# A vision-tower kernel: reordered first loads, three tiles' patch statistics on ScalarE, earlier spectral products, second normalisation by ScalarE and whole groups

## The chip, the cores and the metric

One core of a Trainium2 chip runs the whole program. The metric is the device time in microseconds of one execution, and the median of several executions is compared. All times inside the kernel come from one profiled execution; its span runs from the first to the last instruction.

## The reference

The program computes one block of a vision tower for 32 images of 3x96x96. In short:

```python
p = patches of 16x16x3                     # (32, 36, 768)
h = layernorm(p) * w1 + b1
h = h @ W + b                              # (32, 36, 192)
h = layernorm(h) * w2 + b2
h = concat(cls, h) + pos                   # (32, 37, 192): L = 37, D = 192
u = layernorm(h)
K = sum_n coef * exp(dA * l)               # state space kernel, from A, B, C, delta
h = h + ifft(fft(u) * fft(K))[:37]         # a causal convolution along the 37 rows
x = layernorm(h)
scores = sigmoid(x @ gate.T)               # 16 experts, each takes its 148 best rows
y  = scatter_add(score * (silu(x Wg) * (x Wu)) Wd)   # routed experts
out = h + y + (silu(x Wsg) * (x Wsu)) Wsd            # and a shared one
```

## The kernel before

**Tiles.** Three images of 37 rows make a tile of 111 rows, with one more row for the convolution (`TP` = 112 partitions). There are `NT` = 11 tiles, t = 0 to 10. They go in `GROUPS` of 4, 4 and 3 tiles through the embedding, and in 6 `PAIRS` of 2 (the last of 1) through the convolution. All five engines run hand-ordered programs, and each instruction waits on named semaphores; an engine works strictly in the order in which its block is written, so that order sets everything below.

**Stages, up to the router.**

1. *Loads.* SP issues (lines 301 to 323) the state space inputs `ssm`, then `W` and the layer norm vector `vec`, then the patches row by row (`xtok`, five pieces `XK` of 2, 2, 4, 1 and 2 tiles) and transposed (`xT`, three groups) in turns, then the DFT matrices `dft` and the shared expert `wsh`. ScalarE's queue issues the constants `cst`, `csti`, then `tok` and the gate weights `gws` (lines 507 to 510). Once the statistics of all 11 tiles are done (`stats1`), SP loads the first two experts into `ring` (lines 325 to 328), since the patches lay there.
2. *First layer norm.* VectorE's `patch_stats` (line 666) takes mean and variance of each patch row of 768 numbers: two `bn_stats` and one `bn_aggr` per tile, then one addition of epsilon for the group. It runs for tiles 0-1, 2-3, 4-7 and, at line 756, for 8-10. GpSimd's `inv_std(0, ...)` turns the variance into 1/std by a power of -0.5 (line 378). The norm itself is folded into the product: TensorE sums the rows of W (`csum`, lines 957 to 961, through ScalarE at line 527), VectorE scales and centres W (line 723), TensorE multiplies (line 969), and VectorE's `embedded(g)` (line 689) scales the product by 1/std and adds a bias into `h`, then takes the statistics of `h` by `stats(a, b, 1, ...)`.
3. *The convolution kernel.* ScalarE and VectorE make powers of exponentials (lines 518 to 534, 737 to 753), GpSimd a coefficient (`co`, lines 400 to 409), VectorE combines them (lines 758 to 767), TensorE sums over the 64 states (line 981), ScalarE copies the sums to SBUF (`K7`, line 546), SP stores them to DRAM and loads them back in another layout (`k3d`, `KL`, lines 330 to 335), TensorE transforms them (line 1030), and ScalarE copies the spectrum to `KF` (lines 552, 553), which raises `kf_done`.
4. *Second layer norm.* VectorE's `tokens(g)` (line 700) runs one instruction a tile twice: (h - mean) * w2 (line 705), then, when GpSimd has 1/std (`rs2`), h * (1/std) + bp (line 710), and then the statistics of the third norm, `stats(a, b, 2, ...)`.
5. *Third layer norm.* GpSimd makes 1/std and -mean/std (`nm`, line 384); ScalarE's `normalise(2, ...)` (line 536) writes u = h * rs + nm.
6. *Convolution, by pairs q.* TensorE's `forward(q)` (line 985), VectorE's `products(q)` with the spectrum (two instructions, lines 784 and 786), GpSimd's `spectrum(q)` (two additions, lines 425 and 427), TensorE's `inverse(q)` (line 1000), VectorE's `add_y(q)` (line 789): h += y, then `stats(a, b, 3, ...)`. GpSimd's `inv_std(3, ...)` and ScalarE's `normalise(3, ...)` make x; TensorE's `channels(q)` (line 1014) transposes it.
7. *Router.* `scores(c)` (line 1045) multiplies x by the gate weights `gw8`; its first call waits for `pool_const`, which GpSimd raises at the end of six copies of constants (`bo`, `gw8`, `trib`, `idb`, `iota2` and a part of `R`, lines 437 to 446). These stand in GpSimd's program behind the whole convolution.

From there on (rounds of a threshold search, shared expert, 16 routed experts) nothing is changed.

**VectorE's order** in the stretch that the change touches is: `patch_stats` of tiles 0-3, W, `fractions`, `patch_stats` of 4-7, `embedded(0)`, powers (lines 749, 753), `patch_stats` of 8-10, lines 758 to 767, `embedded(1)`, `tokens(0)`, `embedded(2)`, `tokens(1)`, `tokens(2)`, wait for `kf_done`, `products(0)`, `products(1)`, then `add_y(q)` and `products(q + 2)` in turns.

## Time and profile before

| what | us |
|---|---|
| median of 3 executions | 321.08 |
| lowest and highest | 318.59 and 321.58 |
| the profiled execution itself | 318.81 |
| its span, first to last instruction | 316.8 |
| TensorE busy | 263.0 (83%) |
| VectorE busy | 185.8 (59%) |
| GpSimd busy | 140.9 (44%) |
| ScalarE busy | 110.1 (35%) |
| mean granted TensorE clock | 0.915 of full |

The profiled execution is 2.27 us below the median of the three and lies at their lower end, and 2.0 us of it are outside its span. The rows below give the start in us from the start of the span. In a row of the timeline neighbouring instructions of one line are merged, and xN is their count (for matmuls, four passes for a float32 product). The bracket says how long the engine sat idle ahead of the row and what released it.

### The profile page before, as it was taken

To read this page: it belongs to the slowest core of one execution; us is meant where nothing else is said; L and a number is where in the kernel's file an instruction comes from. 1 tells how busy PE (TensorE), PEld (TensorE's weight loads), DVE (VectorE), ACT (ScalarE), POOL (GpSimd) and SP (SyncE) were. 2 spreads that over 40 slices of the span, in tenths; PEclk is the share of its full clock that TensorE was granted. 3 is DMA by queue.
4 is the path that set the end of the run, shared out by engine and by line. 5 is a ranking of instruction groups with operands and counts; after the bars stand their busy time and mean duration, and the time that the engine had idled before them with its cause. 6 is when DMAs were issued, how large, how long until landed. Compare 5 with 4: busy or idle time off the path is not lost.

```text
span 316.8 us, 5473 instructions
## 1 busy us (share of the span) xinstructions
PE 263.0 (83%) x2125; PEld 214.2 (68%) x2125; DVE 185.8 (59%) x411; ACT 110.1 (35%) x198; POOL 140.9 (44%) x145
## 2 busy tenths in 40 slices
PE   0769925569678998867899999999999999999970
PEld 0768925224345443756698899988988988989960
DVE  1499999985951788366475665444445344445430
ACT  2994003241343443001143334423334433334410
POOL 4023741264770634005435884663355654442342
PEclk9999975557957999789999999999999999999996
DMA  8999656000120000001364657756577666567111
GB/s 229 278 294 323 207 190 259 8 0 0 51 68 4 0 0 0 3 25 42 93 217 154 180 197 252 233 145 177 208 252 253 203 178 182 196 249 238 16 14 14
DMA packets 17142, 44.63 MB, mean 141 GB/s; under 512 B 2810, under 2 KB 10708, under 8 KB 15076
## 3 DMA queue, kind: packets, MB, share of 16 engines
q1 hardware_dynamic: 12468, 40.08, 36.7%
q0 software_dynamic: 4096, 3.64, 7.8%
q10 hardware_dynamic: 560, 0.67, 0.7%
q8 instruction: 12, 0.20, 0.2%
q14 instruction: 6, 0.05, 0.0%
HBM read 40.67 MB, written 3.71 MB: 140 GB/s over the span
## 4 chain that ended last, share of the span: by engine, by line
PE 64%; DVE 24%; DMA 4%; issue 3%; POOL 2%; ACT 1%; SPq 1%; POOLq 1%; DVEq 0%; ACTq 0%
PE fw L1177 10%; PE fw L1184 9%; PE fw L1179 8%; PE bank L1198 6%; PE bank L1200 5%; PE bank L1199 5%; DMA ring<-in_xtok 4%; PE bank L1168 4%; DVE st L680 3%; DVE st L670 3%; PE bank L1128 2%; DVE RA L854 2%; PE fw L1075 2%; PE fw L1073 2%; PE bank L1010 2%
## 5 line engine op out<-in xcount | busy, mean ns | idle before, releaser
L482 POOL DMA_INDIRECT out<-co,idn x32 | 47.0, 1467 | 64.9 <-DMA out<-co,idn 34.9
L473 POOL DMA_INDIRECT co<-x3d,idm x32 | 40.5, 1264 | 30.9 <-DVE scs L873 18.6
L894 DVE TENSOR_TENSOR conv<-conv,fw 128x444 f32<-128x444 f32 x32 | 19.8, 617 | 53.0 <-ACT conv L607 53.0
L1198 PE MATMUL bank<-dhi,hhi 128*84 128x192 f32 x180 | 45.9, 255 | 0.1
L1200 PE MATMUL bank<-dhi,hlo 128*84 128x192 f32 x180 | 45.3, 252 | 0.0
L1199 PE MATMUL bank<-dlo,hhi 128*84 128x192 f32 x180 | 45.2, 251 | 0.0
L1177 PE MATMUL fw<-conv,ring 128*128 128x148 f32 x192 | 43.1, 306 | 0.6 <-ACT conv L602 0.6
L1179 PE MATMUL fw<-conv,ring 128*128 128x148 f32 x192 | 39.8, 289 | 0.0
L378 POOL TENSOR_TENSOR rs<-ve,half 112x4 f32<-112x4 f32 (+3 forms) x15 | 15.6, 1039 | 46.3 <-DVE ve L687 26.8
L607 ACT ACTIVATE conv<-fw 128x444 f32<-128x444 f32 x32 | 17.3, 542 | 51.7 <-PE fw L1186 51.7
L1184 PE MATMUL fw<-conv,ring 64*128 64x148 f32 x192 | 32.6, 303 | 0.0
L1186 PE MATMUL fw<-conv,ring 64*128 64x148 f32 x192 | 32.6, 303 | 0.0
L1177 PEld LDWEIGHTS fw<-conv,ring 128*128 128x128 f32 x192 | 29.7, 189 | 4.0 <-issue 2.3
L907 DVE TENSOR_TENSOR hlo<-conv,hhi 128x444 fp32r<-128x444 f32 x32 | 19.9, 621 | 18.6 <-ACT hhi L614 18.6
L1179 PEld LDWEIGHTS fw<-conv,ring 128*128 128x128 f32 x192 | 30.3, 190 | 0.0
L1198 PEld LDWEIGHTS bank<-dhi,hhi 128*84 128x84 f32 x180 | 27.3, 152 | 2.7 <-issue 2.4
L1184 PEld LDWEIGHTS fw<-conv,ring 64*128 64x128 f32 x192 | 25.5, 186 | 4.9 <-issue 4.9
L1199 PEld LDWEIGHTS bank<-dlo,hhi 128*84 128x84 f32 x180 | 27.3, 152 | 0.0
L1200 PEld LDWEIGHTS bank<-dhi,hlo 128*84 128x84 f32 x180 | 27.2, 151 | 0.0
L614 ACT ACTIVATE hhi<-conv 128x444 fp32r<-128x444 f32 x32 | 18.4, 574 | 22.0 <-DVE conv L894 22.0
L1186 PEld LDWEIGHTS fw<-conv,ring 64*128 64x128 f32 x192 | 25.5, 186 | 0.0
L913 DVE TENSOR_TENSOR dlo<-ring,dhi 128x1152 fp32r<-128x1152 f32 x16 | 21.7, 1356 | 5.2 <-ACT dhi L620 5.2
(185 smaller groups left out, 501.5 us busy)
## 6 DMA issues: line engine op xcount, KB each, us to landing
ring<-in_Wexp SPq DMA_DIRECT2D x16, 1152.0 KB, 5.6
ring<-in_Wexp SPq DMA_DIRECT2D x16, 576.0 KB, 7.1
RA<-in_xT SPq DMA_DIRECT2D x2, 1344.0 KB, 18.1
ring<-in_xtok SPq DMA_DIRECT2D x2, 672.0 KB, 10.6
ring<-in_xtok SPq DMA_DIRECT2D x1, 1344.0 KB, 19.4
RA<-in_xT SPq DMA_DIRECT2D x1, 1008.0 KB, 20.9
wsh<-in_Wsh SPq DMA_DIRECT2D x1, 864.0 KB, 16.4
x3d<-u SPq DMA_DIRECT2D x5, 168.0 KB, 2.1
```

What stands on the lines that cost most here:

```text
L473: g_.indirect_dma_start(out=xg[0:n, e % 2, hf, :], out_offset=None, in_=x3d, in_offset=row_list(idm[0:n, e, hf:hf + 1])).then_inc(gath[e % ...
L482: g_.indirect_dma_start(out=out_rows, out_offset=row_list(idn[0:n, e, hf:hf + 1]), in_=ob[0:n, e % 2, hf, :], in_offset=None, compute_op=A ...
L894: v.tensor_tensor(hT[:, k, 3 * hf:3 * hf + 3, :].rearrange("p f c -> p (f c)"), sg[:, hf, :], bank[2 * hf + 1][:, 0:3 * CAP], ALU.mult).th ...
L907: v.tensor_tensor(hlo[:, k, c], hT[:, k, 3 * hf:3 * hf + 3, :].rearrange("p f c -> p (f c)"), hhi[:, k, c].bitcast(F32), ALU.subtract).the ...
L913: v.tensor_tensor(dlo[:, k, :], ring[:, k, WD:WLEN], dhi[:, k, :].bitcast(F32), ALU.subtract).then_inc(s["dlo_done"], 1)
L1177: t_.matmul(G[:, c], w[:, WG + a:WG + a + P], xgT[:, k, 0, :], start=(f == 0), stop=False, skip_group_check=True)
L1179: t_.matmul(U[:, c], w[:, WU + a:WU + a + P], xgT[:, k, 1, :], start=(f == 0), stop=False, skip_group_check=True)
L1184: t_.matmul(G[:, c], w[D2:P, a:a + P], xgT[D2:P, k, 1, :], start=False, stop=(f == 2), skip_group_check=True)
L1186: mm = t_.matmul(U[:, c], w[0:D2, a:a + P], xgT[0:D2, k, 0, :], start=False, stop=(f == 2), skip_group_check=True)
L1198: t_.matmul(o, hhi[:, k, c], dhi[:, k, w], start=(f == 0), stop=False)
L1199: t_.matmul(o, hhi[:, k, c], dlo[:, k, w], start=False, stop=False)
L1200: mm = t_.matmul(o, hlo[:, k, c], dhi[:, k, w], start=False, stop=(f == FT - 1))
```

## The change

- SP loads the first patches (tiles 0-1) ahead of `vec` and `W`, which go in this order. ScalarE's queue loads the first 24 columns of `cst` by themselves; the columns of the constants are reordered for that (`C_OFF` first), and ScalarE waits for this small piece alone.
- `patch_stats(8, NT)` goes from VectorE. ScalarE takes these three tiles' statistics: three `Identity` with an accumulator (minus the mean) and three `Square` with an accumulator, after its `Sin`. GpSimd makes variance plus epsilon of the sum, and then the power. SP's expert loads wait for 8 tiles of VectorE and 3 of ScalarE.
- GpSimd's six copies of constants go ahead of its first power.
- Second layer norm: `stats(..., 1, ...)` makes -mean too, GpSimd makes -mean/std as well, ScalarE runs h = h * rs + nm in place, one instruction a tile, and VectorE multiplies by w2 and adds bp in two instructions for a whole group.
- VectorE runs `products(0)` ahead of `tokens(2)`; GpSimd runs `spectrum(0)` ahead of `inv_std(2, *GROUPS[2])`.
- In the loop of pairs, for the first four pairs, -mean and variance plus epsilon are made by GpSimd (two small instructions) in place of VectorE's two (lines 686, 687); the last two pairs stay as they were.

```diff
-            sp.dma_start(Wr[:, :, :], W.rearrange("(c p) d -> p c d", p=P)).then_inc(ld_w, 16)
-            sp.dma_start(vec[:, :, :], lnw).then_inc(ld_w, 16)
...
             load_xk(0)
+            sp.dma_start(vec[:, :, :], lnw).then_inc(ld_w, 16)
+            sp.dma_start(Wr[:, :, :], W.rearrange("(c p) d -> p c d", p=P)).then_inc(ld_w, 16)
             load_xk(1)
...
-            sp.wait_ge(s["stats1"], NT)
+            sp.wait_ge(s["stats1"], ACT_STATS)
+            sp.wait_ge(s["ssq_done"], NT - ACT_STATS)
...
-            def inv_std(k, a, b, ready, done, shift=True):
+            def inv_std(k, a, b, ready, done, shift=True, whole=False):
 
                 pool.wait_ge(s[ready], b)
+                if whole:
+                    own(g_.tensor_scalar(ve[:, k, a:b], mv[k][:, a:b, 1], EPS, None, ALU.add))
+                    own(g_.tensor_scalar(nmu[:, k - 1, a:b], mv[k][:, a:b, 0], -1.0, None, ALU.mult))
+                    own.settle()
                 ins = g_.tensor_tensor(rs[:, k, a:b], ve[:, k, a:b], half[:, a:b], ALU.pow)
                 if not shift:
                     ins.then_inc(s[done], 1)
                     return
                 own(ins)
                 own.settle()
-                g_.tensor_tensor(nm[:, k, a:b], nmu[:, k - 2, a:b], rs[:, k, a:b], ALU.mult).then_inc(s[done], 1)
+                g_.tensor_tensor(nm[:, k, a:b], nmu[:, k - 1, a:b], rs[:, k, a:b], ALU.mult).then_inc(s[done], 1)
...
+            pool.wait_ge(ld_c, 32)
+            own(g_.tensor_copy(bo[:, :], cst[:, C_BO:C_BO + P]))
+            own(g_.tensor_copy(trib[:, :], cst[0:NP, C_TRI:C_TRI + NP]))
+            own(g_.tensor_copy(idb[:, :], ident[0:NP, 0:NP]))
+            own(g_.tensor_copy(iota2[:, :, :], cst[0:NP, C_IOTA:C_IOTA + CAP].unsqueeze(2).to_broadcast([NP, CAP, 2])))
+            pool.wait_ge(ld_g, 16)
+            own(g_.tensor_copy(gw8[:, :, :, :], gws[:, :, :].unsqueeze(2).to_broadcast([P, 2, REP, E])))
+            g_.tensor_copy(
+                Rv[:, :, :, 0:2], cst[0:NP, C_TOK:C_TOK + 2 * NT].rearrange("p (t k) -> p t k", k=2)
+                .unsqueeze(2).to_broadcast([NP, NT, E, 2])).then_inc(s["pool_const"], 1)
             inv_std(0, *GROUPS[0], "stats1", "rs1", shift=False)
             pool.wait_ge(ld_t, 16)
             g_.tensor_tensor(bp, bp, posr, ALU.add).then_inc(s["bp_done"], 1)
             inv_std(0, *GROUPS[1], "stats1", "rs1", shift=False)
-            inv_std(1, *GROUPS[0], "mv2_done", "rs2", shift=False)
+            inv_std(1, *GROUPS[0], "mv2_done", "rs2")
...
-            inv_std(0, *GROUPS[2], "stats1", "rs1", shift=False)
-            inv_std(1, *GROUPS[1], "mv2_done", "rs2", shift=False)
+            pool.wait_ge(s["ssq_done"], NT - ACT_STATS)
+            own(g_.tensor_scalar(ve[:, 0, ACT_STATS:NT], ssq[:, ACT_STATS:NT], 1.0 / PD, EPS, ALU.mult, ALU.add))
+            own.settle()
+            g_.tensor_tensor(rs[:, 0, ACT_STATS:NT], ve[:, 0, ACT_STATS:NT], half[:, ACT_STATS:NT],
+                             ALU.pow).then_inc(s["rs1"], 1)
+            inv_std(1, *GROUPS[1], "mv2_done", "rs2")
             inv_std(2, *GROUPS[0], "mv3_done", "rs3")
-            inv_std(1, *GROUPS[2], "mv2_done", "rs2", shift=False)
+            inv_std(1, *GROUPS[2], "mv2_done", "rs2")
             inv_std(2, *GROUPS[1], "mv3_done", "rs3")
-            inv_std(2, *GROUPS[2], "mv3_done", "rs3")
...
             spectrum(0)
+            inv_std(2, *GROUPS[2], "mv3_done", "rs3")
             spectrum(1)
             for q in range(NPAIR):
-                inv_std(3, *PAIRS[q], "mv4_done", "rs4")
+                inv_std(3, *PAIRS[q], "mv4_done", "rs4", whole=q < NPAIR - 2)
                 if q + 2 < NPAIR:
                     spectrum(q + 2)
...
-            act.dma_start(cst[:, :], cf).then_inc(ld_c, 16)
+            act.dma_start(cst[:, 0:C_ID], cf[:, 0:C_ID]).then_inc(ld_a, 16)
+            act.dma_start(cst[:, C_ID:], cf[:, C_ID:]).then_inc(ld_c, 16)
...
+            act.wait_ge(ld_xk[3], 16)
+            act.wait_ge(ld_xk[4], 16)
+            for t in range(ACT_STATS, NT):
+                a_(scrap[:, t - ACT_STATS, :], xtile(t), ACT.Identity, scale=-1.0 / PD,
+                   accum_out=nm[:, 0, t:t + 1]).then_inc(s["mean_done"], 1)
+            for t in range(ACT_STATS, NT):
+                act.wait_ge(s["mean_done"], t - ACT_STATS + 1)
+                a_(scrap[:, t - ACT_STATS, :], xtile(t), ACT.Square, bias=nm[:, 0, t:t + 1],
+                   accum_out=ssq[:, t:t + 1]).then_inc(s["ssq_done"], 1)
...
-                    a_(u[:, t, :], h[:, t, :], ACT.Identity, bias=nm[:, k, t:t + 1],
+                    a_((u if k > 1 else h)[:, t, :], h[:, t, :], ACT.Identity, bias=nm[:, k, t:t + 1],
                        scale=rs[:, k, t:t + 1]).then_inc(s[done], 1)
 
+            normalise(1, *GROUPS[0], "rs2", 1, "n2_done")
...
+            normalise(1, *GROUPS[1], "rs2", 2, "n2_done")
             normalise(2, *GROUPS[0], "rs3", 1, "u_done")
+            normalise(1, *GROUPS[2], "rs2", 3, "n2_done")
...
-            def stats(a, b, k, ready):
+            def stats(a, b, k, ready, whole=True):
 
                 for t in range(a, b):
                     own(v.bn_stats(st1[:, t, :], h[:, t, :]))
                 own.settle()
+                if not whole:
+                    for t in range(a, b):
+                        v.bn_aggr(mv[k][:, t, :], st1[:, t, :]).then_inc(s[ready], 1)
+                    return
                 for t in range(a, b):
                     own(v.bn_aggr(mv[k][:, t, :], st1[:, t, :]))
                 own.settle()
-                if k >= 2:
-                    own(v.tensor_scalar(nmu[:, k - 2, a:b], mv[k][:, a:b, 0], -1.0, None, ALU.mult))
+                if k:
+                    own(v.tensor_scalar(nmu[:, k - 1, a:b], mv[k][:, a:b, 0], -1.0, None, ALU.mult))
                 v.tensor_scalar(ve[:, k, a:b], mv[k][:, a:b, 1], EPS, None, ALU.add).then_inc(s[ready], b - a)
 
...
-                for t in range(a, b):
-                    own(v.scalar_tensor_tensor(h[:, t, :], h[:, t, :], mv[1][:, t, 0:1], w2m,
-                                               ALU.subtract, ALU.mult))
-                dve.wait_ge(s["rs2"], g + 1)
+                dve.wait_ge(s["n2_done"], b)
+                own(v.tensor_tensor(h[:, a:b, :], h[:, a:b, :], w2m.unsqueeze(1).to_broadcast([TP, b - a, D]),
+                                    ALU.mult))
                 own.settle()
-                for t in range(a, b):
-                    own(v.scalar_tensor_tensor(h[:, t, :], h[:, t, :], rs[:, 1, t:t + 1], bp,
-                                               ALU.mult, ALU.add))
+                own(v.tensor_tensor(h[:, a:b, :], h[:, a:b, :], bp.unsqueeze(1).to_broadcast([TP, b - a, D]),
+                                    ALU.add))
                 own.settle()
                 stats(a, b, 2, "mv3_done")
...
-            dve.wait_ge(ld_xk[3], 16)
-            dve.wait_ge(ld_xk[4], 16)
-            patch_stats(8, NT)
...
             tokens(0)
             embedded(2)
             tokens(1)
-            tokens(2)
...
-                stats(a, b, 3, "mv4_done")
+                stats(a, b, 3, "mv4_done", whole=q >= NPAIR - 2)
 
             dve.wait_ge(s["kf_done"], 1)
             products(0)
+            tokens(2)
```

## Rows read from the trace of the kernel before

**Rows 1.** Windows: us from:to, length, busy us (count) by engine, PEclk, DMA share, GB/s

```profile
58.00:67.00 9.00, 7.25 (x12) 3.19 (x12) 8.45 (x37) 4.11 (x10) 2.35 (x3) 0.50 0.02 4
67.00:75.00 8.00, 5.98 (x10) 3.04 (x11) 4.12 (x7) 1.42 (x3) 4.90 (x6) 0.50 0.00 0
```

**Rows 2.** Timeline, 9 to 18 us: start, us, engine, line, operation, xcount, idle before

```profile
9.49 6.15 PE L959 MATMUL bank<-Wr,vec 128*128 128x192 f32 x24 [9.49 <-DMA vec<-in_lnw]
...
11.86 1.94 DVE L670 BATCH_NORM_STATS2 st<-ring 112x6 f32<-112x384 f32 x4 [5.82 <-DMA ring<-in_xtok]
13.72 0.33 ACT L527 ACTIVATE csum<-bank 128x192 f32<-128x192 f32 x1 [0.30 <-PE bank L959]
...
14.55 1.94 DVE L670 BATCH_NORM_STATS2 st<-ring 112x6 f32<-112x384 f32 x4 [0.15 <-DMA ring<-in_xtok]
...
17.04 1.07 DVE L723 SCALAR_TENSOR_TENSOR big<-Wr,vec,csum 128x192 f32<-128x192 f32 x3
```

**Rows 3.** Timeline, 28 to 43 us

```profile
28.22 3.06 POOL L378 TENSOR_TENSOR rs<-ve,half 112x4 f32<-112x4 f32 x1 [9.28 <-DVE ve L675]
...
30.43 1.97 ACT L534 ACTIVATE RB<-RB 128x2112 f32<-128x2112 f32 x1 [4.44 <-DVE RB L737]
...
34.39 4.39 DVE L753 TENSOR_TENSOR RB<-RB,RA 128x960 f32<-128x960 f32 x3
...
35.87 1.70 POOL L402 TENSOR_TENSOR co<-RB,ssm 128x192 f32<-128x192 f32 x1
...
41.07 0.59 POOL L409 TENSOR_TENSOR co<-co 128x192 f32<-128x192 f32 x1
...
42.13 0.41 DVE L758 SCALAR_TENSOR_TENSOR co<-co,cst 128x192 f32<-128x192 f32 x1
```

**Rows 4.** Timeline, 53 to 70 us

```profile
53.29 0.81 ACT L546 ACTIVATE big<-fw 28x384 f32<-28x384 f32 x1 [0.68 <-PE fw L981]
...
60.19 1.41 DVE L710 SCALAR_TENSOR_TENSOR h<-h,rs,tok 112x192 f32<-112x192 f32 x4
...
61.56 1.62 PE L1030 MATMUL bank<-KL,dft 42*112 42x192 f32 x4
...
63.37 1.07 DVE L705 SCALAR_TENSOR_TENSOR h<-h,mv,tok 112x192 f32<-112x192 f32 x3
...
63.61 0.33 ACT L553 ACTIVATE KF<-bank 112x192 f32<-112x192 f32 x1
...
67.06 0.95 DVE L784 TENSOR_TENSOR RB<-fw,KF 112x768 f32<-112x768 f32 x1
```

**Rows 5.** Timeline, 69 to 90 us

```profile
69.02 2.87 PE L997 MATMUL fw<-u,dft 112*112 112x384 f32 x4 [3.01 <-ACT u L540]
...
71.69 2.77 PE L1010 MATMUL bank<-RB,dft 112*112 112x384 f32 x4
...
74.49 0.55 DVE L793 TENSOR_TENSOR h<-h,bank 112x384 f32<-112x384 f32 x1 [3.88 <-PE bank L1010]
...
83.26 0.63 DVE L686 TENSOR_SCALAR nmu<-mv 112x2 f32<-112x2 f32 x1
...
84.04 0.70 POOL L378 TENSOR_TENSOR rs<-ve,half 112x2 f32<-112x2 f32 x1 [0.17 <-DVE ve L687]
...
84.81 0.19 POOL L384 TENSOR_TENSOR nm<-nmu,rs 112x2 f32<-112x2 f32 x1
...
85.76 1.00 POOL L425 TENSOR_TENSOR RB<-RB 112x384 f32<-112x384 f32 x1 [0.76 <-DVE RB L786]
...
88.70 0.56 DVE L793 TENSOR_TENSOR h<-h,bank 112x384 f32<-112x384 f32 x1
```

**Rows 6.** Timeline, 83 to 96 us

```profile
92.58 1.01 PE L1023 MATMUL bank<-cst,u 112*128 112x112 f32 x4 [0.69 <-ACT u L540]
...
94.66 0.66 POOL L444 CAST R<-cst 111x352 bf16<-111x352 f32 x1
...
95.38 1.03 PE L1050 MATMUL fw<-big,gw 128*128 128x395 f32 x1 [1.78 <-POOL R L444]
```

29 lines of the change are left out of this document (11 added, 18 removed).

## The prediction, before the kernel was run

> **What bounds the kernel now.** I read the busy shares of the page first, then the windows, then the chain of waits for the stretch that the diff touches, and last the timeline of each engine there. The page says that TensorE is the busiest engine, but the change touches only the first 100 us, and there the windows tell another story: from 58 to 67 us VectorE is busy 8.45 of 9.00 us and then, from 67 to 75 us, only 4.12 of 8.00, while TensorE is granted half its clock (0.50, that is 1.2 of 2.4 GHz) in both [rows 1]. The chain of waits goes through VectorE nearly without a break from the landing of the second piece of patches at 14.5 us to 67 us. So I count VectorE's time up to its first `products`, then the bubble behind it, then the loop of pairs, then the step to the router. Behind the router nothing changes, and I take any time won at the first `scores` as won at the end.
>
> **First loads: 0 us.** VectorE gets the first patches at 11.86 and the second piece at 14.55, at once after the first one's statistics [rows 2]. The bytes ahead of the second piece are the same in either order, so only the first moves: it takes W's place (W was there at 9.49, when TensorE began), and VectorE then waits longer for the second, still to 14.5. W lands where the first patches did, about 11.9. ScalarE's `csum` came 4.2 us after TensorE's start (13.72 - 9.49), so now at 16.1, and the scaling of W that needs it starts at 17.04 [rows 2]: 0.6 us to spare. Behind `csum` on ScalarE stand `angles(1)`, the exponentials and the sines, 2.4 us later; the second sine starts at 30.43 after an idle wait of 4.44 us for VectorE [rows 3], so that hides it. If W came a microsecond later still, VectorE would lose some 0.5 us. The extra small constant load delays ScalarE's other loads by one issue; none is needed before 17 us.
>
> **Statistics on ScalarE: 0 us, not 3.4.** VectorE's part that goes away runs from the end of the powers (34.39 + 4.39 = 38.78) to 42.2. But line 758, next in order, also waits for GpSimd's coefficient, which ended at 41.07 + 0.59 = 41.66 and was covered by these statistics until 42.13 [rows 3]. So at most 0.5 us can be won. Against it stands one more GpSimd instruction, `nm` of the second norm, ahead of the coefficient. It is a 0.19 us operation [rows 5], but beside VectorE's powers GpSimd's operations last 1.70 us where they last 0.59 alone [rows 3], one for each of VectorE's. With one more in the file I take +0.6 us, from bounds of +0.2 and +1.7. Line 758 then starts at 42.3: 0.2 us later than before, in place of 3.4 earlier. ScalarE's six passes over 768 numbers: 2112 numbers took 1.97 us [rows 3], so 0.75 each by length and not over 1.97; from 32.4 they end by 37 to 44, and ScalarE's next fixed duty is near 50. SP's expert loads move earlier by some 3 us and share no time with the K store. That stall has only changed its owner.
>
> The Trainium skill, SBUF — State Buffer, section with the single rule on contention, says that the pair of ports shared by VectorE and GpSimd is an exclusive lock, taken also by a VectorE instruction with two SBUF inputs against GpSimd's reads. The trace agrees: a power on four columns took 3.06 us when it began beside a VectorE instruction of 2.35 us [rows 3], and 0.70 to 1.2 us elsewhere. By the rule taken strictly, `tokens(2)` beside `spectrum(0)`, which the new order puts side by side, would cost VectorE both additions, 2.0 us where I take 0.6 below, and the gain would be 4.8 us in place of 5.9.
>
> **Whole groups: -2 us ahead of products(0).** A pass over four tiles takes 1.41 us now, and the other one 1.07 for three, so 1.43 for four [rows 4]. VectorE with 768 numbers in one instruction takes 0.95, with a pitch of 0.87 (112x768, though one input is in PSUM) [rows 4]. Two passes: 2.85 before, 1.75 to 1.9 after, so 1.0 us a group of four and 0.7 for the group of three. The bounds for one such instruction are 0.6 and 1.4 us, 0.9 is the nearest row. The added minus-mean costs 0.07 us each. The new wait of VectorE is for ScalarE (`n2_done`). Group 1's path is VectorE's statistics at 51.7, GpSimd's power and `nm` (1.3 us alone, up to 3 beside the group passes), then ScalarE's four instructions of 0.46 us behind its `K7` copies, which end at 54.1 [rows 4]: ready by 56.7. VectorE asks for it at 57.9, after `embedded(2)`. Behind that wait stands everything; cover 1.2 us. Group 2 is ready by 62.3, and is asked for at 66.
>
> **products(0) ahead of tokens(2).** `tokens(2)` started at 63.37 [rows 4]. With +0.2, two times -1.0 and +0.15, VectorE reaches the wait for `kf_done` at 61.7. But `kf_done` is not there: ScalarE's copy ended at 63.61 + 0.33 = 63.94 [rows 4], and its chain (K7 copies, a store and a load through DRAM, the product at 61.56, the copies) starts at line 767, which moved by +0.2. So it comes at 64.1, and VectorE idles about 2.4 us: what the whole groups gave is largely lost here. Products(0) starts at 64.1 in place of 67.06: 2.9 us earlier, and ends at 65.9. TensorE's forward(2), which began at 69.02 behind products(0) [rows 5] and runs 2.87, follows forward(1) and starts at 66.1. Its tiles are ready: ScalarE writes them after `KF`, 64.1 to 65.9. Then inverse(0), 2.77 at half clock: its end goes from 74.46 to 71.7. VectorE meanwhile does tokens(2): two passes of 0.7 us. Here GpSimd's spectrum(0) starts at the same moment, and both sides read SBUF: I add 0.6 us to VectorE (bounds 0 and 2.0, the length of the two additions of 1.00 [rows 5]). With statistics of 1.4, tokens(2) ends at 69.4 (only then does GpSimd need `inv_std(2)` of the last group, so that spectrum(0) goes ahead of it delays nothing) and products(1) at 71.1. The first `add_y` starts at 71.4, the mean of TensorE's 71.7 (70.5 if the clock rises on the way) and VectorE's 71.1, where it was 74.49 [rows 5]. **-3.1 us**; bounds -2.0 and -3.9.
>
> **The loop of pairs: -1.0 us.** Before, four rounds took 88.70 - 74.49 = 14.21 us [rows 5], bound by VectorE. Its two small instructions cost about 0.6 us a round, of which most is a wait: minus-mean takes 0.63 us while GpSimd adds the spectrum [rows 5]. Without them VectorE would need 3.25 a round. But GpSimd then has the two small ones (0.15 each, from 0.19 for `nm`; bounds 0.1 and 0.8), the power 0.70, `nm` 0.19, waits 0.25 and two additions of 1.00 with a pitch of 0.95: 3.4 us a round [rows 5]. GpSimd becomes the bound. In order from `add_y(0)` = 0: the third pair's spectrum starts at 3.3, the fourth's at 6.7, the fifth's at 10.1; an `add_y` followed its spectrum by 88.70 - 85.76 = 2.94 [rows 5]; so `add_y(4)` starts at 13.0 in place of 14.21. That is 1.2 less. The last two pairs keep their operations, and the same count gives only 0.8 at `add_y(5)`. The router asks first for `channels(4)`, then for the rest. I take **-1.0**.
>
> **Constants: -1.8 us.** `channels(4)` ran 92.58 to 93.6, and the first score product at 95.38 waited 1.78 us for GpSimd's last copy [rows 6]. The six copies (2.1 us together) move to the idle stretch of GpSimd from 7.6 to 17 us. They wait for `gws`, at about 12.5: 3 us of cover before the first power, and more before `embedded(0)` needs that. So scores(0) starts right behind `channels(4)`. **-1.8 us**, from 0 at the least if ScalarE's last copies were late, to 2.8 if the clock, 0.5 there, is up.
>
> **Sum.** -3.1 - 1.0 - 1.8 = -5.9 us against the profiled 318.81: 312.9. That execution is 2.27 under the median of 321.08, at the low end of the runs. On the median's footing I say 315.0.
>
> **Rivals.**
> 1. *GpSimd takes more than it relieves.* Each small operation costs about a power, 0.70: a round of 4.5 us, 4.4 us given back: gain 1.5, time 319.6. For it: operations of one or four columns on GpSimd last 0.56 to 1.2. Against: `nm` at 0.19 is the same shape. Chance 0.13, gains of 0.5 to 3.2.
> 2. *Slower: the lock on GpSimd in the loop.* If the two added operations are each time shut out as the 3.06 us power was, a round of GpSimd costs 2.8 us more than counted, four rounds 11: 321.08 - 5.9 + 11 = 326. It decides from 1.5 us more a round (6.2 in all). Against: in the loop VectorE's products and `add_y` have an input in PSUM, and the power beside them took its usual 0.70 [rows 5]. Chance 0.04.
> 3. *The clock.* Half clock held to about 75 us before. TensorE's work from 63 us on now has no break of 3 us as ahead of 69.02 [rows 5], and the same before the scores. If the full level comes some 5 us earlier and stays, inverse(0), forward(3) and the score products run at twice the pace: 2 to 3 us more, time 312. Chance 0.20.
> 4. *The K chain or the new ScalarE step is late*, so products(0) starts at 66 rather than 64: gain 4, time 317. Chance 0.13.
> 5. *VectorE's removed work shortens the path after all* (statistics -3.4, as a busy count would have it): the K chain and all behind come 3 us earlier: 312. Against: the coefficient ends at 41.66 whatever VectorE does. Chance 0.02.
>
> The forecast itself has 0.48, with its own range of 313.5 to 316.5. To hold 8 in 10 I reach from 311.0, rival 3, to 318.8, near rival 1. A measurement of this kernel tells about 1%, 3.2 us, from no change. Faster by over 1% (below 317.9): the forecast, rivals 3, 4 and 5: 0.83. Same: rival 1: 0.13. Slower: rival 2: 0.04.
>
> **What would show it.** Right: VectorE idles about 3 us ahead of line 758 on GpSimd; it idles 2 to 3 us on `kf_done` ahead of products(0) at 64; the first `add_y` starts near 71.4; in the loop the waits of TensorE are on GpSimd, at 3.4 us a round; `scores` follows `channels(4)` with no idle time, near 89.5. Wrong: line 758 before 41.5 (the statistics did count), rounds above 3.9, an idle VectorE in tokens(1) waiting for ScalarE, or W's scaling later than 17.5.

## The result, and the profile after

The changed kernel takes 309.8 us (median of 4 executions, 308.81 to 310.96), the kernel before, measured beside it, 320.9 us. The ratio is 0.967, with a 95% interval of 0.961 to 0.973: it is 3.3% faster. The same kernel measured again in a later set of runs gives 0.971 (0.964 to 0.978). The forecast was 315.0 us, with a range of 311.0 to 318.8. The direction was right, the gain came out at almost twice the forecast 5.9 us, and the time lies below the range. The medians differ by 11.1 us, the two profiled executions below by 8.35: the first of them lies 2.1 us under its median, the second 0.7 us over it. The ratios leave out slow executions, those over 1.5% above the fastest of their kernel; the profiles of e2 and e11 are of such executions.

| | before | after |
|---|---|---|
| profiled execution | 318.81 | 310.46 |
| its span | 316.8 | 308.7 |
| VectorE busy | 185.8 | 180.3 |
| ScalarE busy | 110.1 | 120.1 |
| GpSimd busy | 140.9 | 144.7 |
| mean granted clock | 0.915 | 0.935 |

The windows of the changed kernel (us, length, busy us and count of TensorE, its weight loads, VectorE, ScalarE and GpSimd, then granted clock, DMA share and GB/s):

```profile
58.00:67.00 9.00, 9.00 (x16) 4.12 (x15) 7.33 (x21) 3.97 (x9) 4.63 (x6) 0.50 0.01 4
67.00:75.00 8.00, 6.83 (x19) 2.82 (x18) 7.83 (x20) 2.41 (x5) 6.50 (x11) 0.99 0.04 12
75.00:92.00 17.00, 12.13 (x52) 6.76 (x50) 8.65 (x27) 9.47 (x19) 10.37 (x21) 1.00 0.17 52
92.00:102.00 10.00, 9.61 (x42) 4.76 (x42) 7.50 (x23) 4.43 (x10) 5.17 (x8) 1.00 0.00 0
```

Against [rows 1] VectorE has no bubble left from 67 to 75 us (7.83 busy of 8.00, it was 4.12), and TensorE runs there at the full level (0.99, 2.4 GHz), where it was still at 0.50. The full level then holds to 102 us.

VectorE's timeline of the changed kernel at the start and at the end of the powers:

```profile
8.05 1.94 DVE L698 BATCH_NORM_STATS2 st<-ring 112x6 f32<-112x384 f32 x4 [2.44 <-DMA ring<-in_xtok]
...
13.93 1.94 DVE L698 BATCH_NORM_STATS2 st<-ring 112x6 f32<-112x384 f32 x4 [3.34 <-DMA ring<-in_xtok]
...
33.64 5.66 DVE L783 TENSOR_TENSOR RB<-RB,RA 128x960 f32<-128x960 f32 x3
41.00 0.42 DVE L785 SCALAR_TENSOR_TENSOR co<-co,cst 128x192 f32<-128x192 f32 x1 [1.70 <-POOL co L430]
```

The first patches are there at 8.05, 3.8 us earlier than in [rows 2], and nothing comes of it: VectorE waits 3.34 us for the second piece. At line 785 (line 758 before) it waits 1.70 us for GpSimd. Its statistics are gone from this place, and the coefficient is the floor. GpSimd's timeline there:

```profile
34.08 0.78 POOL L394 TENSOR_TENSOR nm<-nmu,rs 112x4 f32<-112x4 f32 x1
...
35.83 0.59 POOL L424 TENSOR_TENSOR co<-RB,ssm 128x192 f32<-128x192 f32 x1
...
38.04 1.70 POOL L427 TENSOR_TENSOR co<-co,ssm 128x192 f32<-128x192 f32 x1
...
40.37 0.59 POOL L430 TENSOR_TENSOR co<-co 128x192 f32<-128x192 f32 x1
```

The collision of [rows 3] has only moved. `nm` (line 394) is new and takes 0.78 us; line 424, which took 1.70 us in [rows 3] (line 402 there), now takes 0.59, though VectorE's powers run beside it, and it is a later product that takes 1.70. From the start of VectorE's line 749/779 to the end of the coefficient GpSimd needs 7.79 us, before 7.74. The one that pays is VectorE, whose three power operations take 5.66 us in place of 4.39, ahead of a wait of 1.70.

Around the first products, all engines:

```profile
56.67 2.87 PE L1024 MATMUL fw<-u,dft 112*112 112x384 f32 x4 [4.54 <-issue]
...
59.48 1.62 PE L1057 MATMUL bank<-KL,dft 42*112 42x192 f32 x4
...
61.02 5.69 PE L1024 MATMUL fw<-u,dft 112*112 112x384 f32 x8
...
61.87 0.96 DVE L810 TENSOR_TENSOR RB<-fw,KF 112x768 f32<-112x768 f32 x1 [1.47 <-ACT KF L581]
...
63.77 1.44 POOL L449 TENSOR_TENSOR RB<-RB 112x384 f32<-112x384 f32 x1 [2.00 <-DVE RB L812]
...
64.39 1.43 DVE L740 TENSOR_TENSOR h<-h,tok 112x576 f32<-112x576 f32 x1
...
66.51 1.82 PE L1037 MATMUL bank<-RB,dft 112*112 112x384 f32 x4
...
69.00 0.54 DVE L819 TENSOR_TENSOR h<-h,bank 112x384 f32<-112x384 f32 x1
```

Read it against [rows 4] and [rows 5]. The K product (line 1057) starts at 59.48, hard behind forward(0), and products(0) at 61.87 in place of 67.06. The second pass of `tokens(2)` takes 1.43 us where the group's first took 0.75, and GpSimd's addition beside it 1.44 in place of 1.00: both are longer while they run beside each other. forward(1) and forward(2) run as one block of 5.69 us, and inverse(0) takes 1.82 us, not 2.77, since the clock has risen. The first `add_y` starts at 69.00, right behind products(1).

GpSimd in one round of the loop:

```profile
74.71 0.22 POOL L385 TENSOR_SCALAR ve<-mv 112x2 f32<-112x2 f32 x1
75.01 0.22 POOL L386 TENSOR_SCALAR nmu<-mv 112x2 f32<-112x2 f32 x1
75.31 0.71 POOL L388 TENSOR_TENSOR rs<-ve,half 112x2 f32<-112x2 f32 x1
76.10 0.20 POOL L394 TENSOR_TENSOR nm<-nmu,rs 112x2 f32<-112x2 f32 x1
76.25 0.99 POOL L449 TENSOR_TENSOR RB<-RB 112x384 f32<-112x384 f32 x1
77.20 1.00 POOL L451 TENSOR_TENSOR RB<-RB 112x384 f32<-112x384 f32 x1
78.29 0.22 POOL L385 TENSOR_SCALAR ve<-mv 112x2 f32<-112x2 f32 x1
```

From 74.71 to 78.29 GpSimd is never idle: 3.58 us a round. The two small operations take 0.22 us each, at a pitch of 0.30. And at the router:

```profile
86.77 0.60 PE L1050 MATMUL bank<-cst,u 112*128 112x112 f32 x4 [1.20 <-ACT u L565]
...
87.21 0.84 PE L1077 MATMUL fw<-big,gw 128*128 128x395 f32 x2
...
92.14 0.16 DVE L836 TENSOR_TENSOR cand<-T,csti 128x1 int32<-128x1 int32 x1 [5.71 <-ACT S L596]
```

The first score product follows the transposes at once, with no wait for the copies as in [rows 6], and the first round of the search starts 4.93 us later. Before, it took 6.73 us (95.38 to 102.11).

Counted in stages, each from the start of the second piece of patch statistics, since that start scatters from 13.9 to 15.8 us from profile to profile:

```
start of ...                before  changed  forecast of the difference  measured
second piece (absolute)      14.55    13.93            0                   -0.62
line 758 / 785               27.58    27.07           +0.2                 -0.51
products(0)                  52.51    47.94           -2.9                 -4.57
first add_y                  59.94    55.07           -3.1                 -4.87
fifth add_y                  74.15    68.85           -4.1 *               -5.30
first score product          80.83    73.28           -5.9                 -7.55
first round of the search    87.56    78.21           -5.9                 -9.35
from there to the end       214.69   216.56            0                   +1.87
```

(* the forecast's -3.1 and -1.0.) The differences down to the search add up, the last line and the 0.62 us come on top: -9.35 - 0.62 + 1.87 = -8.1 us, the difference of the spans. The stretch behind the search has the same program in all kernels of this case; it took 213.3 to 216.6 us in 16 profiles, so the 1.87 us are scatter. Up to products(0) the stages of profiles that have the same program there agree to 0.1 us. Behind it the clock moves stages that no edit touches: from the first to the fifth `add_y` the changed kernel takes 13.78 us, and e7 below, which has the same program there, 14.78. An end-to-end time of one profile tells no more than 1.5 us.

### The profile page after: what moved, and what is told of

Its sections match the earlier page's. It is cut to its first block, busy times and chain, and to the rows that moved or that the text cites. A ratio compares the mean times of both kernels' runs of the same rounds, so it can differ in the third digit from the quotient of the medians.

```text
span 308.7 us, 5475 instructions
## 1 busy us (share of the span) xinstructions
PE 260.0 (84%) x2125; PEld 212.5 (69%) x2125; DVE 180.3 (58%) x380; ACT 120.1 (39%) x221; POOL 144.7 (47%) x157
## 4 chain that ended last, share of the span: by engine, by line
PE 66%; DVE 16%; POOL 7%; DMA 4%; issue 3%; ACT 1%; POOLq 1%; SPq 1%; DVEq 0%; ACTq 0%
PE fw L1204 10%; PE fw L1211 9%; PE fw L1206 8%; PE bank L1225 6%; PE bank L1227 5%; PE bank L1226 5%; PE bank L1195 4%; DMA ring<-in_xtok 4%; PE bank L1155 3%; DVE RA L881 2%; PE fw L1102 2%; PE fw L1100 2%; DVE st L698 2%; PE fw L1101 2%; DVE RB L767 1%
```

## The experiments

All stage times below are from the second piece of statistics. "The whole" is the ratio to the kernel before, with its interval; the kernel before was measured again beside each set of runs (medians of 318.5 to 319.7 us).

```
                         785    K product  products(0)  add_y 0  add_y 4  scores  search   whole
before                  27.58     47.01       52.51      59.94    74.15    80.83   87.56
changed                 27.07     45.55       47.94      55.07    68.85    73.28   78.21   0.967 (0.961-0.973)
changed, again          27.09     45.56       47.96      55.09    68.85    73.28   78.21   0.971 (0.964-0.978)
e1  order back          27.07     45.54       49.36      56.80    70.19    74.95   81.25   0.980 (0.970-0.989)
e2  K product first     27.07     45.47       50.00      57.13    71.69    76.48   84.11   0.980 (0.969-0.990)
e3  idle products       27.07     45.23       46.91      54.04    69.53    73.97   78.91   0.974 (0.967-0.981)
e4  small ops back      27.88     46.37       48.77      55.90    70.55    74.87   79.81   0.979 (0.973-0.986)
e5  statistics back     28.70     47.17       49.57      56.69    70.58    75.02   79.95   0.980 (0.971-0.989)
e6  second norm back    27.75     47.18       49.58      58.21    73.71    78.14   83.07   0.989 (0.979-0.998)
e7  copies back         27.06     45.53       47.92      55.05    69.83    76.30   84.02   0.991 (0.987-0.996)
e8  loads back          27.86     46.31       48.71      55.84    69.61    74.04   78.98   0.983 (0.975-0.992)
e9  old, K first        27.53     45.87       52.46      58.95    73.83    80.05   87.98   0.997 (0.993-1.002)
e10 old, idle products  27.54     46.96       52.46      57.31    72.23    78.42   86.32   0.995 (0.991-1.000)
e11 minus-mean on ACT   27.06     45.52       47.92      55.05    67.66    72.35   78.42   0.964 (0.957-0.971)
e13 old, copies early   27.53     46.95       52.45      59.49    73.71    78.03   82.96   0.985 (0.981-0.989)
e14 e11 + idle products 27.06     45.53       47.93      55.06    67.67    72.00   76.93   0.965 (0.960-0.970)
```

**e1: products(0) behind tokens(2) again.**

```diff
+            inv_std(2, *GROUPS[2], "mv3_done", "rs3")
             spectrum(0)
-            inv_std(2, *GROUPS[2], "mv3_done", "rs3")
...
             tokens(1)
+            tokens(2)
...
             products(0)
-            tokens(2)
             products(1)
```

> The changed kernel with products(0) behind tokens(2) again (and spectrum(0) behind the last inv_std(2)). In the changed kernel products(0) starts at 61.9 us after 1.5 us of idle, the first add_y at 69.0, the first score product at 87.2, and TensorE works without a break from 56.7 to 68.3. Theory A (the order matters through TensorE: forward(2) waits for products(0), so TensorE gets a break and its clock rises later): products(0) near 63.3, the first add_y at 70 to 72, the score products at 89 to 91, the whole 1.5 to 3 us slower than the changed kernel. Theory B (the order only fills the 1.5 us of idle time): the first add_y within 0.5 us of 69.0, since the collision of tokens(2) with spectrum(0) goes too, and no difference at the end.

Products(0) starts 1.4 us later, the first `add_y` 1.7, the search 3.0, as theory A says. forward(2) waits 1.34 us, and inverse(0) is back at 2.77 us at half clock. The order matters through TensorE. Of the 3.0 us at the search, 1.4 are slower score products (6.30 us from the first of them to the search, in place of 4.93), which one profile cannot ascribe to the order.

**e2: the K product ahead of forward(0).**

```diff
             pe.wait_ge(ld_f, 16)
-            forward(0)
             pe.wait_ge(ld_k, 16)
...
             mm.then_inc(s["kf_ps"], 1)
+            forward(0)
             forward(1)
```

> The changed kernel with the product of the spectrum of K (line 1057) ahead of forward(0) on TensorE. Theory A (in the changed kernel K's trip through DRAM ends at 59.4, at the same moment as forward(0), so neither can be taken away alone): the K product still starts at 59.4, forward(0) runs 61.0 to 63.9, products(0) starts at 64.0 in place of 61.9, the whole about 2 us slower. Theory B (forward(0) alone held the K product, the trip ends well before): the K product starts by 58.5 and products(0) by 63.0.

The K product does not start earlier (45.47 against 45.55), and products(0) starts 2.1 us later: theory A. In the changed kernel the trip through DRAM and forward(0) end together. At the search it is 5.9 us late, more than the 2 of theory A: the loop takes 14.56 us and the stage from the scores to the search 7.63, with the clock at 0.50 from 89 us, and this one profile does not show that the edit did it.

**e9: the same in the kernel before.**

> The kernel before with the product of the spectrum of K (line 1030) ahead of forward(0) on TensorE. There it started 7.46 us after the last K7 copy, in the changed kernel and four of its variants 6.4 to 6.6. Theory A (in the kernel before it stood behind forward(0), and K itself was back from DRAM 1 us earlier): 6.5 us, kf_done 0.95 us earlier, and no difference at the end, since VectorE reaches products(0) only at 67. Theory B (the trip through DRAM set it, as the prediction took it): 7.4 us, nothing moves.

ScalarE's last K7 copy and the K product of this run:

```profile
52.52 0.81 ACT L546 ACTIVATE big<-fw 28x384 f32<-28x384 f32 x1 [0.64 <-PE fw L981]
...
59.75 1.59 PE L1029 MATMUL bank<-KL,dft 42*112 42x192 f32 x4 [7.26 <-DMA KL<-k3d]
```

From the end of the copy at 53.33 the K product starts 6.42 us later, in the kernel before 7.46, and TensorE waits for DMA alone. So K had been back from DRAM about 1 us before it was used. kf_done comes 1.2 us earlier, and the whole does not change (0.997). Theory A. At the router of the same run:

```profile
91.60 0.60 PE L1023 MATMUL bank<-cst,u 112*128 112x112 f32 x4 [1.49 <-ACT u L540]
93.93 1.69 PE L1050 MATMUL fw<-big,gw 128*128 128x395 f32 x2 [1.73 <-POOL R L444]
```

channels(4) takes 0.60 us, as at the full level, and the score products behind the wait for the copies run at half: the granted clock is 1.00 up to 93.0 us and 0.50 from 93.1, so it fell inside that wait.

**e3: idle products that keep the clock up.** Nine products ahead of line 1008 and five ahead of forward(0), into free banks; nothing reads them.

```diff
...
+            for _i in range(5):
+                t_.matmul(bank[7][0:TP, 0:384], dft[:, 0:TP], dft[:, 0:384], start=True, stop=True)
             forward(0)
```

> The changed kernel with 9 idle products ahead of line 1008 and 5 ahead of forward(0), on TensorE, written to free banks: they keep it at work from 40 to 47 and from 52 to 56 us. Theory A (the half clock from 45 to 66 us lies on the path, through the sums over the states, 4.7 us, forward(0) and the K product): the clock stays at 1.00, the sums take 3 us or less, K comes back from DRAM by 58, products(0) starts at 60.3, when VectorE reaches it, and the first add_y at 67 to 68, the whole 1 to 2 us faster than the changed kernel. Theory B (VectorE and the trip through DRAM set the time there, the clock is off the path): products(0) within 0.3 us of 61.9 and no difference at the end.

Neither theory holds. The windows of this run:

```profile
50.00:58.00 8.00, 6.62 (x59) 4.13 (x56) 7.69 (x31) 5.20 (x10) 4.18 (x5) 1.00 0.02 4
58.00:67.00 9.00, 5.86 (x17) 2.38 (x16) 8.35 (x24) 4.00 (x9) 5.25 (x7) 1.00 0.02 4
67.00:75.00 8.00, 6.70 (x11) 3.42 (x12) 5.36 (x12) 2.41 (x5) 5.76 (x10) 0.57 0.07 22
```

The clock is at 1.00 to 67 us and forward(0) takes 1.54 us, not 2.87, but the sums over the states hardly shorten (K7 0.25 us earlier), so the K product, which waits for K's trip, starts only 0.32 us earlier. It then takes 0.90 us in place of 1.62: products(0) is 1.0 us earlier, and the first `add_y` too. Then TensorE, being faster, has breaks (5.86 busy of 9.00), and the clock falls at 68 us, in a break of 1.59 us: from the first to the fifth `add_y` 15.5 us in place of 13.8. What was won in front is lost behind it.

**e4: the two small operations back on VectorE.**

```diff
-                inv_std(3, *PAIRS[q], "mv4_done", "rs4", whole=q < NPAIR - 2)
+                inv_std(3, *PAIRS[q], "mv4_done", "rs4", whole=False)
...
-                stats(a, b, 3, "mv4_done", whole=q >= NPAIR - 2)
+                stats(a, b, 3, "mv4_done")
```

> The changed kernel with minus-mean and variance plus epsilon of all pairs on VectorE again. Theory A (moving them made GpSimd the bound at 3.6 us a round in place of VectorE at 3.85): from the first to the fifth add_y 14.2 us in place of 13.8, the whole 0.3 to 0.7 us slower. Theory B (the move is what shortened the loop by more, through the waits of VectorE for GpSimd): 15 us and more, the whole over 1 us slower.

From the first to the fifth `add_y` 14.65 us in place of 13.78 (VectorE's round is 3.85, its minus-mean takes 0.63 beside GpSimd's additions again). That is about halfway between theory A's 14.2 and theory B's 15. Once the 0.8 us below are taken off, the search is 0.8 us late, over the 0.3 to 0.7 of A and under the 1 of B. The clock stays at 1.00 in the loop, so the 0.87 us are VectorE's. The 0.8 us ahead of line 785 come from a late landing of the third piece (0.74 us of waiting), not from the edit.

**e5: the statistics back on VectorE.**

```diff
...
+            patch_stats(8, NT)
             dve.wait_ge(s["co_done"], 2)
```

ScalarE's six passes go, and GpSimd and SP wait for VectorE's statistics as before.

> The changed kernel with the statistics of tiles 8 to 10 on VectorE again, between the powers and line 785. Counted from the second piece of statistics, line 785 starts 27.07 us later in the changed kernel, where it waits 1.7 us for GpSimd, and 27.58 in the kernel before. Theory A (GpSimd's chain was the floor in the kernel before and hid the 3.4 us, but the added nm operation has since stretched VectorE's own powers from 4.4 to 5.7 us, so in the changed kernel VectorE would be late again): 28.8 us, and products(0) and all behind it 1.7 us later. Theory B (GpSimd covers the statistics here too): 27.1 to 27.6 us and no more than 0.5 us in all. Theory C (a busy count): 3.4 us later.

28.70: theory A, to 0.1 us. The removal is worth 1.6 us in the changed kernel, because the added `nm` stretches VectorE's powers; against the kernel before it is worth 0.5 at most.

**e6: the second normalisation back on VectorE, tile by tile.**

```diff
-            normalise(1, *GROUPS[0], "rs2", 1, "n2_done")
...
-                dve.wait_ge(s["n2_done"], b)
-                own(v.tensor_tensor(h[:, a:b, :], h[:, a:b, :], w2m.unsqueeze(1).to_broadcast([TP, b - a, D]),
-                                    ALU.mult))
+                for t in range(a, b):
+                    own(v.scalar_tensor_tensor(h[:, t, :], h[:, t, :], mv[1][:, t, 0:1], w2m,
+                                               ALU.subtract, ALU.mult))
+                dve.wait_ge(s["rs2"], g + 1)
...
```

> The changed kernel with the second normalisation tile by tile on VectorE again, without ScalarE's part and without nm of this norm on GpSimd. Theory A (the two passes cost 1.0 us more a group, they delay the third norm's statistics of group 0 and with them forward(0), and the K product stands behind forward(0)): forward(0) 1 us later, the K product too, products(0) 1 us later, tokens(2) another 0.7, the first add_y 1.7 us later than in the changed kernel, counted from the second piece of statistics. Theory B (the K trip through DRAM alone sets products(0), and VectorE's time ahead of it is spare): products(0) at the same time, the first add_y 0.7 us later.

The K product again starts 7.54 us after the K7 copy, behind forward(0). From line 785 products(0) comes 21.83 us later, in the changed kernel 20.87: 1.0 us, theory A. The first `add_y` is 2.5 us late by the same count, more than the 1.7 expected: one pass of `tokens(2)` beside spectrum(0) takes 2.55 us where it took 1.07. Then the clock falls inside a break of 2.55 us ahead of forward(3), and the loop takes 15.5 us. VectorE without the `nm` operation on GpSimd:

```profile
36.24 4.40 DVE L782 TENSOR_TENSOR RB<-RB,RA 128x960 f32<-128x960 f32 x3
43.55 0.42 DVE L784 SCALAR_TENSOR_TENSOR co<-co,cst 128x192 f32<-128x192 f32 x1 [2.91 <-POOL co L430]
```

The powers are back at 4.40 us, VectorE waits 2.91 for the coefficient, and line 784 starts 27.20 us after the second piece once a wait of 0.55 for the third is taken off, as in the changed kernel. So `nm` costs nothing on the path.

**e7 and e13: GpSimd's copies.** e7 puts them behind the loop again in the changed kernel:

```diff
-            pool.wait_ge(ld_c, 32)
-            own(g_.tensor_copy(bo[:, :], cst[:, C_BO:C_BO + P]))
...
             inv_std(0, *GROUPS[0], "stats1", "rs1", shift=False)
...
+            pool.wait_ge(ld_c, 32)
+            own(g_.tensor_copy(bo[:, :], cst[:, C_BO:C_BO + P]))
...
             pool.wait_ge(s["st_out"], 1)
```

> The changed kernel with GpSimd's six copies behind the loop of pairs again. Theory A (copies and clock): the first score product waits some 2.1 us more for them, and the break on TensorE may lower the clock for the score products: from the last add_y to the first round of the search 9 to 11 us in place of 6.9. Theory B (the wait alone): 9.0 us. Theory C (hidden): 6.9.

TensorE's timeline of this run at the router:

```profile
87.85 1.01 PE L1051 MATMUL bank<-cst,u 112*128 112x112 f32 x4 [0.90 <-ACT u L566]
90.43 1.69 PE L1078 MATMUL fw<-big,gw 128*128 128x395 f32 x2 [1.57 <-POOL R L459]
91.91 1.52 PE L1079 MATMUL fw<-big,gw 128*128 128x395 f32 x2
```

Theory A in kind, though from the last `add_y` to the search it takes 11.91 us (6.92 in the changed kernel), over the 9 to 11 of that theory. The first score product starts 3.0 us later, waits 1.57 us for the copy, and with the clock at 0.50 from 85 to 92 us its two halves take 3.2 us where they take 1.7. From there to the search 7.72 us in place of 4.93. Of the 5.8 us lost at the search, 1.0 lies in the loop, ahead of the copies: there the clock fell between 82 and 83 us, and the transposes in the first row, still ahead of the wait, take 1.01 us in place of 0.60. The whole loses 2% (0.991 beside 0.967 and 0.971), as much as any single part; e6 (0.989) cannot be told from it. e13 makes this one move in the kernel before (the same diff, the other way round):

> The kernel before with GpSimd's six copies moved to its idle stretch ahead of the first power, and nothing else of the change. Theory A (the move gives the wait of 1.8 us and no more by itself, since the last rounds of the old loop have already let the clock fall): from the fifth add_y to the first score product 4.9 us in place of 6.7, from there to the first round of the search 6.7 to 8, the whole 1.8 us faster (ratio 0.994). Theory B (the move alone also keeps the clock up through the score products): 4.9 us for the second figure too, the whole 3.5 to 4.8 us faster (0.985 to 0.989).

The windows of this run at the router:

```profile
85.00:92.00 7.00, 4.06 (x21) 2.51 (x22) 5.29 (x21) 3.31 (x8) 5.29 (x10) 1.00 0.16 49
92.00:102.00 10.00, 9.41 (x42) 5.02 (x40) 3.35 (x9) 6.25 (x12) 3.10 (x6) 1.00 0.09 27
```

Theory B, against what the forecast says: from the fifth `add_y` to the scores 4.32 us in place of 6.68, from there to the search 4.93 in place of 6.73, the clock at 1.00 throughout, and the whole 1.5% faster (4.7 us). I had given this edit 1.8. Of the 4.6 us that this profile is ahead at the search, 0.45 come ahead of the first `add_y`, where the edit changes nothing.

**e8: W ahead of the patches again.**

```diff
             sp.dma_start(ssm[:, :, :], ssmT).then_inc(ld_ssm, 16)
+            sp.dma_start(Wr[:, :, :], W.rearrange("(c p) d -> p c d", p=P)).then_inc(ld_w, 16)
+            sp.dma_start(vec[:, :, :], lnw).then_inc(ld_w, 16)
...
             load_xk(0)
-            sp.dma_start(vec[:, :, :], lnw).then_inc(ld_w, 16)
-            sp.dma_start(Wr[:, :, :], W.rearrange("(c p) d -> p c d", p=P)).then_inc(ld_w, 16)
```

> The changed kernel with W and vec loaded ahead of the first patches again. In the changed kernel's profile the second piece of statistics started at 13.93, in the kernel before at 14.55. Theory A (the order is worth nothing, the landing times scatter by as much from run to run: 13.9, 14.4, 13.9, 14.0 and 15.2 in the five profiles with the new order): between 13.9 and 15.2, all behind it shifted alike, and no difference at the end. Theory B (the order is worth 0.6 us): 14.5 or later in every one.

The second piece is at 14.84, inside the scatter of the new order (13.9 to 15.8), and behind it all stages are those of the changed kernel but for a wait of 0.70 us for the third piece. The old order also stands in the kernel before, e9, e10 and e13, where the second piece is at 14.55, 13.88, 14.28 and 13.92. Three of these five lie under 14.5, so theory B does not hold, and nothing tells the two orders apart.

**e10: idle products in the kernel before.**

```diff
+            for _i in range(2):
+                t_.matmul(bank[7][0:TP, 0:384], dft[:, 0:TP], dft[:, 0:384], start=True, stop=True)
             pe.wait_ge(s["kf_done"], 1)
...
+            pe.wait_ge(s["pr_done"], 2 * NPAIR)
+            t_.matmul(bank[3][0:TP, 0:384], dft[:, 0:TP], dft[:, 0:384], start=True, stop=True)
             pe.wait_ge(s["pool_const"], 2)
```

> The kernel before with two idle products on TensorE in the break between forward(1) and forward(2) (66 to 69 us) and one ahead of the first score product. Nothing else moves, so it shows the clock alone. Theory A (the clock is what separates the two kernels on TensorE): full clock well before 75 us, from products(0) to the first add_y 6.2 to 6.9 us in place of 7.4, and from the first score product to the first round of the search 4.9 us in place of 6.7; the whole 1.5 to 3 us faster than the kernel before. Theory B (the breaks do not decide the clock): 7.4 and 6.7, no difference.

TensorE's timeline of this run ahead of the loop:

```profile
65.48 2.62 PE L1035 MATMUL bank<-dft 112*112 112x384 f32 x4
68.70 1.52 PE L997 MATMUL fw<-u,dft 112*112 112x384 f32 x4 [0.60 <-ACT u L540]
70.06 1.50 PE L1010 MATMUL bank<-RB,dft 112*112 112x384 f32 x4
```

The first row is the two idle products in the break of 3 us (two products are x4, so each float32 product of these rows counts as two); forward(2) now takes 1.52 us and inverse(0) 1.50, where [rows 5] has 2.87 and 2.77. From products(0) to the first `add_y` 4.85 us in place of 7.43: theory A, and more than it said. At the router it does not hold: 7.90 us. The clock falls at 85 us, is back at 1.00 from 89 to 91.5, and falls again inside what is left of the wait for the copies (1.06 us, ahead of 92.70). So 2.6 us of clock were there to be had in the old order up to the first `add_y`; 2.4 us remain at the first score product, and 1.2 at the search.

**e11 and e14: a faster version.** In the loop ScalarE makes minus-mean for the first four pairs.

```diff
...
+                if q < NPAIR - 2:
+                    act.wait_ge(s["mv4_done"], PAIRS[q][1])
+                    a_(nmu[:, 2, PAIRS[q][0]:PAIRS[q][1]], mv[3][:, PAIRS[q][0]:PAIRS[q][1], 0], ACT.Copy,
+                       scale=-1.0).then_inc(s["nmu_done"], 2)
                 normalise(3, *PAIRS[q], "rs4", q + 1, "x3_done")
```

> The changed kernel with minus-mean of the first four pairs on ScalarE, which has 2 us of idle time a round, in place of GpSimd. Theory A (GpSimd's queue is the bound of the loop at 3.58 us a round, VectorE needs 3.11): a round of 3.28, from the first to the fifth add_y 12.6 to 13.0 us in place of 13.8, the whole 0.8 to 1.2 us faster than the changed kernel. Theory B (the loop from add_y over products, spectrum and inverse back to add_y sets it, not GpSimd's queue): 13.5 us or more, no gain.

GpSimd's timeline of this run, one round of the loop:

```profile
71.21 0.24 POOL L385 TENSOR_SCALAR ve<-mv 112x2 f32<-112x2 f32 x1
71.54 0.71 POOL L387 TENSOR_TENSOR rs<-ve,half 112x2 f32<-112x2 f32 x1
72.32 0.20 POOL L395 TENSOR_TENSOR nm<-nmu,rs 112x2 f32<-112x2 f32 x1
72.47 0.99 POOL L450 TENSOR_TENSOR RB<-RB 112x384 f32<-112x384 f32 x1
73.43 0.99 POOL L452 TENSOR_TENSOR RB<-RB 112x384 f32<-112x384 f32 x1
74.40 0.21 POOL L385 TENSOR_SCALAR ve<-mv 112x2 f32<-112x2 f32 x1
```

GpSimd's round is 3.19 us (71.21 to 74.40), still without idle time, and four rounds take 12.61 us in place of 13.78: theory A. The search starts no earlier, though: the clock fell at 85 us in that profile, and the stage from the scores to the search takes 6.07 us. e14 adds an idle product behind channels(2) and channels(3):

```diff
                     channels(q - 2)
+                if q >= NPAIR - 2:
+                    t_.matmul(bank[1][0:TP, 0:384], dft[:, 0:TP], dft[:, 0:384], start=True, stop=True)
```

> The variant with minus-mean on ScalarE, plus one idle product on TensorE behind channels(2) and behind channels(3), in the breaks of the last two rounds. Theory A (there the clock fell and made the score products slow, 6.07 us to the first round of the search in place of 4.93): 4.93 us with the clock at 1.00 from 75 to 92 us, first to fifth add_y 12.6 to 12.7, the whole 1.5 to 2.5 us faster than the changed kernel (ratio 0.962 to 0.966). Theory B (the idle products hold up channels, or the fall comes in any case): 6 us and more, no faster than the variant without them (0.964).

Both stages are as theory A has them: 12.61 and 4.93 us, the search 1.28 us earlier than in the changed kernel. End to end the ratios of the two variants are 0.964 and 0.965 beside 0.967 and 0.971, and the intervals overlap, so the gain in the loop is shown in the stages and not in the whole. That the idle products kept the clock up at the scores is not shown: eight other profiles with the copies early have 4.93 us there without them.

**e12: the changed kernel again.**

> The changed kernel itself once more, beside the others on one chip: both theories expect its stage times as in the first profile (from the second piece of statistics to line 785 27.1 us, to products(0) 47.9, to the first add_y 55.1, from there to the fifth 13.8), and a ratio to the kernel before between 0.96 and 0.975. If the landing of the first loads and the clock behind the router scatter by themselves, these two move (second piece between 13.9 and 15.5 us; from the first round of the search to the first expert's product 49 to 52 us) and the stage times do not.

All stages within 0.02 us of the first profile; the second piece at 14.45, and 215.04 us behind the start of the search in place of 216.56.

## Why the prediction was wrong

Three terms of the sum were too small: the clock at the scores, which it had at nothing (1.8 us and 0.45 more), `kf_done` (1.0) and the new `nm` (0.7); the loop was given too much (0.6). Step by step, in the forecast's order:

- *First loads, 0 us.* The first piece came earlier and only the wait moved, as said; `csum` came at 15.81 (16.1 was the estimate). The second piece was 0.62 us earlier in this profile, which lies inside the scatter (e8).
- *Statistics.* Right that GpSimd's coefficient is the floor and that a busy count (3.4 us) would mislead. Wrong in one term: the added `nm` was taken at +0.6 us and costs 0 on GpSimd's chain (e6). VectorE paid for it in its powers, so that it waits 1.70 us ahead of line 785 and not the 3 that were forecast. The stage came out at -0.51, not +0.2: **0.7 us** of the error.
- *Whole groups, 1.0 us a group.* An instruction took 0.95 us at a pitch of 0.99, two passes 1.98 in place of 2.94, less 0.08 for minus-mean: 0.9 us. Right in kind and nearly in size.
- *kf_done at 64.1.* This step failed. I took the K product's start at 61.56 as the end of its trip through DRAM. It stood behind forward(0) in TensorE's program, with K in SBUF for 1 us (e9; in e6 it stands behind forward(0) again). Since whole groups advance forward(0), `kf_done` moved by 1.0 us more than its source at line 794: **1.0 us**. The idle wait of VectorE was 1.47 us, not 2.4.
- *First add_y.* From products(0) 7.13 us against the 7.3 forecast, the collision of `tokens(2)` with `spectrum(0)` cost 0.68 us (0.6 forecast). The Trainium skill, SBUF — State Buffer, section on its two separate sides, lets whichever starts first have the shared ports for its whole instruction, while the other fully blocks. The trace agrees that both lose: the two additions took 1.44 and 1.51 us in place of 1.00, VectorE's second pass 1.43 in place of 0.75. But VectorE lost 0.68 us, and not the 2.0 of both additions that the forecast drew from the rule.
- *The loop, -1.0.* GpSimd did become the bound. Its round was 3.58 us, not 3.4: the small operations cost 0.30 each, not 0.15. The loop gave 0.43 us: **0.6 us** too much forecast.
- *Constants, -1.8.* The wait went as said. What was missing is TensorE's clock, which I had left to a rival. In this pair of profiles transposes and score products at the full level give 0.45 us up to the first score product and **1.8 us** from there to the search. Of 12 profiles with the copies early, 9 have 4.93 us in this last stage; of 4 with the copies late, none (6.7 to 7.9), and in two of these (e9, e10) the clock was at 1.00 when the wait for the copies began and fell inside it.

5.9 + 0.7 + 1.0 + 0.1 - 0.6 + 0.45 + 1.8 = 9.35 us. So rival 3, the clock, came true at the scores on top of the forecast; a chance of 0.20 was low beside 9 profiles of 12, and its 312 us were not low enough, for it was priced without the other misses. Its other half came true as well, and gave little: the clock rose at 67.2 us, in the kernel before at 75.0, but at half clock inverse(0) would have ended at 66.51 + 2.77 = 69.28 (an estimate), only 0.3 us behind products(1). The other rivals did not happen.

What stays open is why the clock falls in the last rounds in some profiles and not in others. In the kernel before and in e7 it had fallen ahead of the wait for the copies (between 88 and 89 us, and between 82 and 83), and in e1, e2 and e11, where nothing waits for copies, it fell around TensorE's wait of 1.2 to 1.5 us for ScalarE ahead of channels(4) (inside it in e2 and e11, 0.1 us behind it in e1). In e13, with the old loop, it did not fall. So the 1.8 us of this pair are not shown to come from the copies alone. The measured ratio of e13 (0.985, or 4.7 us, where the wait is 1.8) says that moving the copies is worth more than the wait on average.

## What to carry to other kernels

A start time that follows a long chain is not yet the end of that chain: look at what stands ahead of the instruction on its own engine, for it may have been ready long before. A wait removed ahead of a block of matmuls can be worth the wait plus what the block gains at the full clock, so price it with both levels when the row shows 0.50, and give each a chance. And when work moves off an engine, count the round of the engine that receives it, with the pitch of its small operations and not their length.
